# First-layer blocks written out, and expert rows weighted and summed by TensorE in the last attention pass

## What was changed

Loops over the blocks become Python loops, so that the code of the four blocks is written out. Engines no longer meet between blocks, only after the last one, and the last block no longer loads, normalises and turns an input for a block that does not follow. In the last pass VectorE makes four diagonal matrices of a token tile's weights in one instruction, TensorE multiplies them with the four gathered row tiles and sums in bank `MB`, and ScalarE and VectorE read that bank in place of `mo`. The schedule `MIX_FROM` is changed to one token tile for every half step from tile 7 on, and the VectorE part stands earlier in a half step.

```diff
-        MIX_FROM = [2 * 6 + 1, 2 * 7, 2 * 7 + 1, 2 * 8, 2 * 8 + 1, 2 * 9, 2 * 9 + 1, 2 * 10, 2 * 10 + 1, 2 * 11,
-                    2 * 12, 2 * 12 + 1, 2 * 13, 2 * 13 + 1, 2 * 13 + 1, 2 * 14]
+        MIX_FROM = [HPP * 7 + j for j in range(NT)]
...
 # every engine
-            with pe.Fori(0, NPASS, 1) as it:
+            for it in range(NPASS):
...
-                turn_input(it + 1, lambda name: emptied(pe, it, jobs.last_in_bank(name)))
-                meet(pe, MEET_A + 5 * (it + 1))
+                if it + 1 < NPASS:
+                    turn_input(it + 1, lambda name: emptied(pe, it, jobs.last_in_bank(name)))
+                if it == NPASS - 1:
+                    meet(pe, MEET_L0)
...
 # TensorE, last pass: after the scores of w0, and at the end of a tile for w1
+                def mix(w):
+                    if kind != LAST or w not in MIX_FROM:
+                        return
+                    j = MIX_FROM.index(w)
+                    if j == 0:
+                        pe.wait_ge(ym_ready, NSLOT_TILES)
+                    else:
+                        pe.wait_ge(gate_ready, j)
+                    pe.wait_ge(diag_ready, j + 1)
+                    pe.wait_ge(gathered[j % GATHERS], 64 * (j // GATHERS + 1))
+                    for k in range(TOP):
+                        last = nc.tensor.matmul(ps[MB][:, 0:D], wdiag[:, k, :], rows4[:, j % GATHERS, k, :], start=(k == 0), stop=(k == TOP - 1))
+                    last.then_inc(mixed, 1)
...
 # ScalarE
-                        if MIX_FROM[j] + 1 == w:
+                        if MIX_FROM[j] == w:
...
-                            nc.scalar.activation(ym[:, j % 2, :], mo[:, MIX[j], :], ACT.Tanh).then_inc(th_ready, 1)
+                            nc.scalar.activation(ym[:, j % 2, :], ps[MB][:, 0:D], ACT.Tanh).then_inc(th_ready, 1)
...
 # VectorE, end of a block
-                dve.wait_ge(x_loaded, (it + 2) * 16)
-                layernorm(xt, xn, (it + 1) * 3 + 1, xn_ready)
+                if it + 1 < NPASS:
+                    dve.wait_ge(x_loaded, (it + 2) * 16)
+                    layernorm(xt, xn, (it + 1) * 3 + 1, xn_ready)
...
-                input_rest(it + 1)
-                assert links[0] == LINKS0, links[0]
-                meet(dve, MEET_A + 5 * (it + 1))
+                if it + 1 < NPASS:
+                    input_rest(it + 1)
+                    assert links[0] == LINKS0, links[0]
+                if it == NPASS - 1:
+                    meet(dve, MEET_L0)
...
 # VectorE, last pass
-            def mix(j):
+            def diagonals(j):
 
                 n = MIX[j]
-                dve.wait_ge(gathered[j % GATHERS], 64 * (j // GATHERS + 1))
+                V.tensor_tensor(wdiag[:], ident.unsqueeze(1).to_broadcast([P, TOP, P]), wts[:, n, :].unsqueeze(2).to_broadcast([P, TOP, P]), ALU.mult).then_inc(diag_ready, 1)
...
-                for k in range(TOP):
-                    w = wts[:, n, k:k + 1]
-                    if k == 0:
-                        ins = V.tensor_scalar(m, rows4[:, j % GATHERS, k, :], w, None, ALU.mult)
-                    else:
-                        ins = V.scalar_tensor_tensor(m, rows4[:, j % GATHERS, k, :], w, m, ALU.mult, ALU.add)
...
-                V.scalar_tensor_tensor(m, ym[:, j % 2, :], 1.0, m, ALU.add, ALU.mult).then_inc(gate_ready, 1)
+                V.scalar_tensor_tensor(mo[:, n, :], ym[:, j % 2, :], 1.0, ps[MB][:, 0:D], ALU.add, ALU.mult).then_inc(gate_ready, 1)
...
-                        if MIX_FROM[j] + 2 == w:
+                        if MIX_FROM[j] + 1 == w:
                             gate(j)
...
                     for g in range(min(2, own)):
                         rest(w0, g)
+                    mix_after(w0)
...
                     for g in range(min(2, own)):
                         rest(w1, g)
+                    mix_after(w1)
```

More of the change, by code:

```diff
@@ L276, in build @@
         oT = s1b("oT", [P, HPP, P])
+        wdiag = s1b("wdiag", [P, TOP, P])
         s1 = s1b("s1", [P, NT, D])
@@ L339, in build @@
         final_chain = sem("final_chain")
-        x1_loaded, mixed, gate_ready, last_ready, th_ready, res_ready = sem("x1_loaded"), sem("mixed"), sem("gate_ready"), sem("last_rows_ready"), sem("tanh_ready"), sem("res_ready")
+        x1_loaded, mixed, gate_ready, last_ready, th_ready, diag_ready, res_ready = sem("x1_loaded"), sem("mixed"), sem("gate_ready"), sem("last_rows_ready"), sem("tanh_ready"), sem("diag_ready"), sem("res_ready")
         block = ctx.enter_context(nc.Block())
@@ L505, in build @@
         LINKS_LN = 2 * NC + 1
-        MEET_A, MEET_L0, MEET_R = 5, 5 + 5 * NPASS, 10 + 5 * NPASS
+        MEET_A, MEET_L0, MEET_R = 5, 10, 15
         ROUTE_JOBS = 5
@@ L539, in during_block @@
                 sp.dma_start(scratch["x1"][bass.ds(it * BLK, BLK), :].rearrange("(c p) d -> p c d", p=P), x1[:]).then_inc(kv_stored, 16)
-                load_x(following)
+                if following < NPASS:
+                    load_x(following)
                 sp.wait_ge(xn1_ready, (it + 1) * NC)
@@ L547, in during_block @@
                     sp.dma_start(scratch[n][:, :, bass.ds(it * BLK, BLK)].rearrange("h d t -> d h t"), t[:].bitcast(F32)).then_inc(kv_stored, 16)
-                load_rope(following)
+                if following < NPASS:
+                    load_rope(following)
                 emptied(sp, it, f"v{NC - 1}")
@@ L552, in during_block @@
                     sp.dma_start(scratch[n][bass.ds(it * BLK, BLK), :].rearrange("(c p) d -> p c d", p=P), t[:].bitcast(F32)).then_inc(kv_stored, 16)
-                meet(sp, MEET_A + 5 * (it + 1))
+                if it == NPASS - 1:
+                    meet(sp, MEET_L0)
                 sp.wait_ge(kv_stored, (it + 1) * 96)
                 sp.sem_inc(pass_stored, 1)
-            with sp.Fori(0, NPASS - 1, 1) as it:
+            for it in range(NPASS):
                 during_block(it, it + 1)
-            during_block(NPASS - 1, NPASS - 1)
-            sp.wait_ge(rope_loaded, 32 * (NPASS + 1))
             for j in range(2):
@@ L1011, in attention_pass @@
                         scores(p, WPP, 0)
+                    mix(w0)
                     for g in range(min(2, own)):
@@ L1042, in attention_pass @@
                         expert_turns(n)
+                    mix(w1)
                 if kind == LAST:
@@ L1086, in _ @@
             meet(act, MEET_A)
-            with act.Fori(0, NPASS, 1) as it:
+            for it in range(NPASS):
                 def take(name, dst, func, rows=P, cols=512, **kw):
@@ L1145, in _ @@
                     nc.scalar.activation(khi[:, h, :], ksum[h % 2], ACT.Copy).then_inc(k_hi, 1)
-                input_norm(it + 1)
+                if it + 1 < NPASS:
+                    input_norm(it + 1)
                 for c in range(NC):
@@ L1149, in _ @@
                     nc.scalar.activation(vhi[:, c, :], bank(f"v{c}"), ACT.Copy).then_inc(vhi_ready, 1)
-                input_turned(it + 1)
-                meet(act, MEET_A + 5 * (it + 1))
+                if it + 1 < NPASS:
+                    input_turned(it + 1)
+                if it == NPASS - 1:
+                    meet(act, MEET_L0)
             act.wait_ge(route_dve, R_LOGIT)
@@ L1308, in _ @@
             nc.gpsimd.memset(raw[:], 0.0).then_inc(cleared, 1)
-            with pool.Fori(0, NPASS, 1) as it:
+            for it in range(NPASS):
                 pool.wait_ge(dt_ready, (it + 1) * 2)
@@ L1333, in _ @@
                 nc.gpsimd.tensor_copy(xn1T[:, :, bass.ds(it * BLK, BLK)], xn1b)
-                meet(pool, MEET_A + 5 * (it + 1))
+                if it == NPASS - 1:
+                    meet(pool, MEET_L0)
             meet(pool, MEET_R)
@@ L1465, in _ @@
             dve.wait_ge(cleared, 2)
-            with dve.Fori(0, NPASS, 1) as it:
+            for it in range(NPASS):
                 links[0] = 0
@@ L1787, in _, with gate @@
                 move_scores(0, i, 0)
-            def mix(j):
+            def diagonals(j):
                 n = MIX[j]
-                dve.wait_ge(gathered[j % GATHERS], 64 * (j // GATHERS + 1))
+                V.tensor_tensor(wdiag[:], ident.unsqueeze(1).to_broadcast([P, TOP, P]), wts[:, n, :].unsqueeze(2).to_broadcast([P, TOP, P]), ALU.mult).then_inc(diag_ready, 1)
+            def gate(j):
+                n = MIX[j]
                 b = n % FEW // 2
                 dve.wait_ge(q_made, query_no(*((NAP - 1, ("Q", HPP - 1, b)) if b else (NAP - 2, ("Q", HPP - 1, NPASS)))) + 1)
-                m = mo[:, n, :]
-                for k in range(TOP):
-                    w = wts[:, n, k:k + 1]
-                    if k == 0:
-                        ins = V.tensor_scalar(m, rows4[:, j % GATHERS, k, :], w, None, ALU.mult)
-                    else:
-                        ins = V.scalar_tensor_tensor(m, rows4[:, j % GATHERS, k, :], w, m, ALU.mult, ALU.add)
[L1802 to L1810, removed]
                 dve.wait_ge(th_ready, j + 1)
```

(8 more changed lines are left out.)

## What the kernel has to compute

```python
x = L0_attn_u                                    # (1, 2048, 256) float32
xn = _layernorm(x)
s = _L0_attn_ref(xn, ...)                        # projections, conv, chunked state scan, gated norm, projection
g = _silu(_L0_ffn_ref(xn, ...))                  # int-quantised gate/up/down
...                                              # the layer's residual sum, then the second layer:
# attention of layer 1: 16 query heads, 4 KV heads, head size 128, causal over 2048 tokens
# experts of layer 1 (64 experts, top 4 of the router's softmax, weights normalised):
def body(acc, expert):
    w1, w2, we = expert
    gate, up = jnp.split(x @ w1.T, 2, axis=-1)
    h = jax.nn.silu(gate) * up @ w2.T
    return (acc + h * we[:, None], None)
# the sum of a token's expert rows, through silu, multiplies its attention output; the residual is added
```

## The kernel as it stood

| | us |
|---|---|
| time, median of 3 runs (lowest, highest) | 2158.53 (2154.91, 2158.73) |
| the profiled execution | 2158.14 |
| its span | 2156.3 |
| PE busy in the span | 1928.4 (89%) |
| DVE busy | 1404.6 (65%) |
| ACT busy | 982.0 (46%) |

### Its profile

How to read it: one execution, slowest core, us unless ns; L and a number is a source line. 1 busy time by engine, 2 the same in 40 slices (tenths; PEclk the granted TensorE clock), 3 DMA queues, 4 the chain that set the end, 5 groups by cost and what they waited for, 6 DMA issues and landing times. The chain is left out here.

```text
span 2156.3 us, 35361 instructions
## 1 busy us (share of the span) xinstructions
PE 1928.4 (89%) x12104; PEld 1679.6 (78%) x12104; DVE 1404.6 (65%) x3491; ACT 982.0 (46%) x2004; POOL 703.0 (33%) x687
## 2 busy tenths in 40 slices
PE   6979797983379999999999999999999999998887
PEld 5748485761268988898899889889988988997776
DVE  6676676658665656665665666566556656665886
ACT  3314232421134555555555555555555555554453
POOL 1202020200672233333323432333353143336763
PEclk9989798886589999999999999999999999999998
DMA  7430301103522222124111211511121151111231
GB/s 269 168 117 0 117 0 57 60 29 127 188 101 84 63 80 66 42 64 140 49 48 54 71 42 55 149 53 51 45 81 45 53 148 55 43 53 40 63 111 37
DMA packets 124596, 168.17 MB, mean 78 GB/s; under 512 B 14464, under 2 KB 93072, under 8 KB 123920
## 3 DMA queue, kind: packets, MB, share of 16 engines
q1 hardware_dynamic: 111168, 132.39, 19.9%
q0 software_dynamic: 12448, 33.59, 4.6%
q10 hardware_dynamic: 816, 0.14, 0.1%
HBM read 101.05 MB, written 65.01 MB: 77 GB/s over the span
## 5 line engine op out<-in xcount | busy, mean ns | idle before, releaser
L1840 DVE TENSOR_TENSOR ptl<-score_banks,pth 128x512 fp32r<-128x512 f32 (+3 forms) x432 | 257.9, 622 | 220.1 <-ACT pth L1204 218.7
L1186 ACT ACTIVATE prob<-prob,negmax 128x128 f32<-128x128 f32 (+15 forms) x256 | 307.7, 1202 | 126.0 <-DVE prob L1783 125.5
L940 PE MATMUL bank<-pth,vh 128*128 128x256 f32 x1088 | 316.5, 291 | 26.4 <-DVE ptl L1840 26.2
L940 PE MATMUL bank<-pth,vl 128*128 128x256 f32 x1088 | 310.3, 285 | 0.0
L940 PE MATMUL bank<-ptl,vh 128*128 128x256 f32 x1088 | 310.1, 285 | 0.0
L887 PE MATMUL score_banks<-kh,qh 128*128 128x512 f32 (+3 forms) x640 | 274.6, 429 | 28.2 <-DVE prob L1783 17.0
L1204 ACT ACTIVATE pth<-score_banks 128x512 fp32r<-128x512 f32 (+3 forms) x432 | 221.3, 543 | 146.3 <-PE score_banks L926 142.6
L1783 DVE TENSOR_SCALAR_CACHE_REDUCE prob<-score_banks,negmax 128x512 f32<-128x512 f32 (+3 forms) x384 | 249.1, 649 | 50.5 <-PE score_banks L889 18.3
L1374 POOL DMA_DIRECT2D scratch_slot_y<-ym x128 | 71.2, 557 | 545.5 <-ACT ym L1234 534.8
L940 PEld LDWEIGHTS bank<-pth,vh 128*128 128x128 f32 x1088 | 208.2, 191 | 44.8 <-issue 35.4
L1840 DVE TENSOR_TENSOR ptl<-bank,pth 128x512 fp32r<-128x512 f32 (+3 forms) x208 | 119.6, 575 | 185.3 <-ACT pth L1204 185.3
(11 more groups left out here) (323 smaller groups left out, 3958.5 us busy)
## 6 DMA issues: line engine op xcount, KB each, us to landing
w1T<-in_L_ffn_gate_up_proj SPq DMA_DIRECT2D x128, 192.0 KB, 2.5
scratch_slot_x<-zero SPq DMA_DIRECT2D x64, 256.0 KB, 2.1
xr<-scratch_slot_x SPq DMA_DIRECT2D x128, 128.0 KB, 3.1
scratch_slot_y<-ym POOLq DMA_DIRECT2D x128, 128.0 KB, 2.9
w2T<-in_L_ffn_down_proj SPq DMA_DIRECT2D x128, 96.0 KB, 2.6
scratch_khi<-khi SPq DMA_DIRECT2D x4, 1024.0 KB, 4.3
scratch_klo<-klo SPq DMA_DIRECT2D x4, 1024.0 KB, 7.4
scratch_vhi<-vhi SPq DMA_DIRECT2D x4, 1024.0 KB, 5.8
```

The lines of the kernel that those rows point to most:

```text
L940: last = nc.tensor.matmul(ps[OB][:, 0:HPP * P], v[:, b, :], pt[:, b].rearrange("p i q -> p (i q)"), start=(b == 0 and x == 0), stop=(b == ...
L1186: nc.scalar.activation(row, row, ACT.Exp, bias=negmax[:, w % 2:w % 2 + 1], scale=-1.0, accum_out=rowsum[:, t % 4, i:i + 1]).then_inc(p_rea ...
L1840: V.tensor_tensor(ptl[:, at, i, :], turn_bank(w, g)[:, 0:n * P].rearrange("p (b q) -> p b q", q=P), pth[:, at, i, :].bitcast(F32), ALU.sub ...
```

## Timing with the edit

The edit hardly moved the run time (-0.35%).

| | before | after |
|---|---|---|
| time, median of 20 runs (lowest, highest), us | 2158.4 (2153.6, 2162.91) | 2149.86 (2145.47, 2154.87) |
| ratio, 95% interval | | 0.9965 (0.9957 to 0.9972) |
| span of the profiled execution, us | 2156.3 | 2143.7 |
| PE busy / DVE busy, us | 1928.4 / 1404.6 | 1932.8 / 1372.3 |

The kernel is 0.35% faster. By the ratio that is 2158.4 x 0.0035 = 7.6 us (6 to 9); the two profiled executions lie further apart, 12.6 us, since the one of after is the fastest of its 20.

The account below looks back on a forecast made before the run. In the last pass TensorE was taken to be held up by VectorE's chains of weighted sums, not to be the limit itself. Gains of 6 + 2 + 5 = 13 us from 2158.5 gave 2145.5, stated as 2146 us, range 2132 to 2160.

Parts of the forecast that it names:

- three terms of the sum: Gains forecast: 6 us in the last pass, 2 from three barriers gone, 5 at the first layer's last block.
- TensorE would stop less, from 36 us of idle time to 11: Last pass: with VectorE's chains of four weighted sums gone, TensorE's idle time falls from 36.0 us to 11.
- The clock would give back 10 us: Last pass: a clock nearer to full than 0.92 cuts TensorE's busy time from 179 to 169 us.
- The products would cost 29 us: Last pass: 64 float32 products of 128x256, two records each, add 29 us to TensorE, 37 at most.
- 29 were forecast: Last pass: VectorE drops 38.8 us of chains, takes on 10 us of diagonals, and so loses about 29 us.
- The last pass would be 6 us shorter: Last pass: 169 us of TensorE work plus 11 idle make about 180 us instead of 186.
- The barriers would give 2 us: First layer: the barrier itself is short, 0.7 us to TensorE's start; three barriers gone give 2 us.
- The last block's unused layernorm and rest would give 5 us: First layer's last block: layernorm (3.9 us) and rest (1.27 us) precede the routing on VectorE; omitting them gives 5 us.
- The way to a slower kernel, 2180 us: Last pass: TensorE waits for diagonals, gathers and gate, stays 36 us idle, adds 29 us; slower by over 0.2%: chance 0.09.

## Review

### Why the prediction was right, and one term of it too large

The forecast was 2146 us in a range of 2132 to 2160, and the kernel took 2149.86 us, 0.35% less than before where 0.6% was forecast. The direction and the mechanism held. All three terms of the sum were too large, the one for the last block of the first layer by half, and the term for the last pass came near through errors that cancel.

- **The main cause.** In the last attention pass VectorE was relieved of four chained sums for each token tile, 38.8 us that stood ahead of the steps on which TensorE waits. By the traces that is worth 4.5 us of some 8. With the products in the last pass alone, and the first layer as before, the kernel took 2153.6 us (ratio 0.9973 to the kernel before, run beside it), and its last pass 218.5 us instead of 223.2. With the sums given back to VectorE, everything else and the new schedule kept, the kernel took 2155.3 us (ratio 0.9978), as much as the blocks written out alone explain (2153.5 us, ratio 0.9979), and the last pass 222.3 us. TensorE was idle for 32.0 us of its last 162 there, at a granted clock of 0.92, and for 12.7 of 157 at 1.00 with the products on TensorE.
- **TensorE would stop less, from 36 us of idle time to 11.** Right in kind, too much in size: over the same stretch of the pass the idle time went from 36.0 to 180.42 - 164.88 = 15.5 us, 20.4 us less and not 25. The 11 was put down without a working.
- **The clock would give back 10 us.** Too low. In the last 160 us of the pass the same work without the products took 113.8 us at a granted clock of 1.00, and 130.1 at 0.91: 16 us. Ahead of one wait of 3.76 us for a chain of sums the granted clock was 1.00; behind it, it was 0.50, the lower of the two levels (1.2 GHz), and a product of 128x512 took 0.63 us and not 0.39. This agrees with the Trainium skill, TensorE: Matmul & The Clock Gate, section "HAM oscillation — how this bites in real kernels", by which a kernel whose work comes in bursts with waits between them starts each burst at the lower clock.
- **The products would cost 29 us.** Nearly right: 30.9 us for 64 products in float32, 0.48 us each. They are not free. With one product of four kept, which leaves three of four expert rows out, the kernel took 2132.4 us, and the last 160 us of the pass lost 14.9 us for 20.2 us of products. This is why taking 26 us off VectorE (29 were forecast; the 16 diagonals took 12.4 us and not 10) and 37 us of stops and slow clock off TensorE (20.4 and 16.4) left a pass only 6 us shorter.
- **The last pass would be 6 us shorter.** In the pair of profiles it was (223.2 to 217.4 us), but the forecast took off 4.6 us too much idle time and added 1.9 us too little of products, and these errors stood against 6 us too little from the clock: the size is in part luck. Over more profiles it is less: three kernels with the sums on VectorE have a last pass of 222.3 us on average (221.2 to 223.2), and three with all the products on TensorE one of 217.7 (217.3 to 218.5), which is 4.5 us.
- **The barriers would give 2 us.** They gave half of that. From a block's router product to the next block's first projection it takes 9.96 us on average over six gaps in the two kernels with loops, and 9.60 over twelve in four written-out ones: 0.36 us each, 1.1 us in all. The wait there is mostly for the layernorm and the split of the next input (at the first gap of the kernel after, 3.70 and 2.21 us), not for the barrier.
- **The last block's unused layernorm and rest would give 5 us.** This is the step that failed in size. The work was on VectorE's path and did go, but from VectorE's last step on the keys to the sum of the exponentials the time fell only from 12.6 to 10.1 us, 2.5 us. Two things had been hidden behind that work. SP, issuing two stores ahead of the barrier, now held VectorE up for 1.63 us and not 0.39, and ScalarE's table load for the exponential, 1.28 us, no longer ran ahead of its operand. With the exponential's table loaded early and SP counted in before its stores, the same way took 7.3 us: the forecast 5 us, gained in full. The load's duration agrees with the 1283 ns that the Trainium skill states for a table load (ScalarE: Activation LUTs, "What ACT_TABLE_LOAD costs").
- **The sum.** Forecast 6 + 2 + 5 = 13 us. The traces show 4.5 us in the last pass, 1.1 at the barriers and 2.5 at the last block's end, 8.1 in all, and the timing 7.6 us (6 to 9). The profiled pair's 12.6 us holds some 3 us more that are not the change's: an input that landed 1.4 us earlier and 1.9 us in unchanged passes.
- **The way to a slower kernel, 2180 us.** It needed TensorE to keep its 36 us of idle time and to wait for each diagonal, gather and gate besides. It did not: before the group of products the profile shows 0.0 us of idle time.

What stays open is how the two halves share the gain. Timed alone, the blocks written out gave 4.5 us and the change of the last pass 5.8, and together 7.6, with intervals that allow them to add up or not. By the ratios the products on TensorE add only some 3 us to the written-out blocks (0.9965 against 0.9979), and the traces of its pass say 4.5. Whether the products would do as well on the old schedule was not tried.

### What to carry to other kernels

Work moved from a helper engine to the engine that sets the pace can pay even at a higher price (26 us saved on VectorE for 31 us spent on TensorE), when it stood ahead of steps the fast engine waits for and those waits also lowered its clock; read both the idle time and the clocked-down work of that stretch before pricing the move. When a tail of work is cut ahead of a barrier, look for who arrives second: a queue still issuing stores and a table load took back 2.8 us of 5.2 us of removed work.

### What the runs showed of the hardware

- **A table load changed sides of a wait.** With the hardware loop the load for the exponential ran at 502.02 us, when ScalarE had passed the barrier and before its operand was begun (503.45). In the written-out code it began at 498.72, once the operand was there. Both kernels with the loop show the first order and the four written-out ones with this end of the block the second. The Trainium skill says, in ScalarE activation tables: per-element evaluation and per-set limits, section "Table sets in the compiler and the runtime", that the back end places table loads per block; a load ahead of the wait where the loop ended a block, and behind it in straight code, is in line with that, but no run here shows it to be the reason. A 128x1 exponential ahead of the barrier moved the load back, at 0.20 us.
- **A VectorE instruction can take two to four times its usual time, here beside GpSimd's tensor operations.** The diagonals took 0.68 us in most cases and 1.38 or 1.28 in two of sixteen, and before, the first of the four sums had a median of 348 ns and a longest of 1385. All of these long ones, and the three of 0.81 to 0.83 us, ran while GpSimd was at a `TENSOR_TENSOR` of its own; those beside nothing but the issue of a gather took their usual time (0.69 us and 0.39 at most). No run changed this alone, so it is a coincidence of the traces and not a tested cause.
- **Blocks of one and the same code took two or three lengths.** From the first projection to the router product the second to fourth blocks took 109.6, 107.1 and 111.7 us before, at granted clocks of 0.91, 0.94 and 0.89, and 107.3, 112.2 and 107.3 after, at 0.94, 0.88 and 0.94. The sums are 328.4 and 326.7: single stages vary by 5 us with the granted clock while the whole hardly moves, so a block must not be judged by one profile.
